# ScalarE's relu ahead of its copies of message parts, and VectorE's load of group numbers ahead of its last part, in the sorted part of a graph network's first layer

## The edit

In ScalarE's list, `hidden(n + 2)` (the relu) moves ahead of `parts(j + 1)` and `middle(j + 1)`. In VectorE's list, the load of the group numbers for the next segment moves from the start of that segment to between `row_sums` and `last_part` of this one; the check of the table and the steps come right behind `subtract_mean`, now for segment j+1 at the end of the turn of j.

```diff
@@ ScalarE, sorted0 @@
                 if more(j, 3):
                     deviation(n + 3, 1 - b)
+                if more(j, 2):
+                    hidden(n + 2)
                 if more(j, 1):
                     parts(j + 1, 1 - b)
                     middle(j + 1, 1 - b)
-                if more(j, 2):
-                    hidden(n + 2)
@@ VectorE @@
-            def sorted0(j, b, i):
-                n = j + FS
-                groups = groups_of(mybir.EngineType.DVE, j)
+            def seen_steps(j, groups):
 
                 seen = (groups[1] & (P - CHUNK)) + CHUNK
                 dve.wait_ge(table_loaded, dve.snap(seen.with_bounds(min_val=CHUNK, max_val=P - CHUNK)))
                 dve.sem_inc(table_seen, 1)
                 steps(j, groups)
+
+            def sorted0(j, b, i):
+
+                n = j + FS
                 if more(j, 3):
                     variance(n + 3, 1 - b)
                 if more(j, 1):
...
                 if more(j, 4):
                     row_sums(n + 4, b, i + 2 + FS // 2)
                 if more(j, 1):
+                    groups = groups_of(mybir.EngineType.DVE, j + 1)
                     last_part(j + 1, 1 - b)
                 if more(j, 4):
                     subtract_mean(n + 4, b)
+                if more(j, 1):
+                    seen_steps(j + 1, groups)
             over_front(front)
             dve.wait_ge(sorted_ready, 1)
             centre(FS + 3, 1, FS // 2 + 1)
+            seen_steps(0, groups_of(mybir.EngineType.DVE, 0))
             over_sorted(dve, sorted0)
```

## The program it belongs to

```python
h = jnp.maximum(_layernorm(x), 0.0)
# first layer, over edges (src, dst)
pair_emb = jnp.concatenate([h[src], h[dst]], axis=-1)
hid = jax.nn.relu(pair_emb @ W1 + b1)
interaction = hid @ W2 + b2
gated = interaction * jax.nn.sigmoid(interaction @ Wg + bg)
summed = jax.ops.segment_sum(gated, src, num_segments=N)
x = x + summed / jnp.maximum(counts, 1.0)[:, None]
# second layer: relational sums over h[src], by dst and edge type; not touched
```

## Baseline

| what | value |
|---|---|
| median of 3 runs | 2764.88 us |
| the profiled execution: time, span | 2757.49 us, 2755.7 us |
| busy, share of the span: PE, DVE, ACT, POOL | 72%, 65%, 37%, 53% |
| 800 to 1000 us (sorted part): busy PE, DVE, ACT, POOL | 148.52, 140.67, 104.76, 137.73 us |
| same stretch: granted clock of TensorE | 0.90 |
| adds to the node table in the sorted part (L1326) | 170, median 424 ns, from 591.3 to 1392.1 us |

### Profiler output for the unedited kernel

The page is one execution under the profiler, slowest core; times in us unless marked ns, Lnnn a source line. Parts: engine busy times, 40 slices in busy tenths (PEclk is TensorE's granted clock), DMA queues, the critical chain, the costliest instruction groups (busy, mean ns, idle before and its releaser), DMA issues.

```text
span 2755.7 us, 72892 instructions
## 1 busy us (share of the span) xinstructions
PE 1997.1 (72%) x22372; PEld 1592.0 (58%) x22373; DVE 1783.2 (65%) x4138; ACT 1012.2 (37%) x1975; POOL 1458.3 (53%) x1390
## 2 busy tenths in 40 slices
PE   4566665337777777777766789988898888888880
PEld 1334443225666666656644567777777777777770
DVE  6989877337677677777689945555555555555545
ACT  1227876225555555554434522222222212111110
POOL 5678878866666666676357644333333333332300
PEclk7777877569889899898967689999989989888975
DMA  5222222152011111111046521111111100000019
GB/s 223 34 33 36 37 37 36 25 156 79 23 24 24 23 23 24 23 24 23 13 156 203 189 54 36 35 35 30 33 29 29 29 29 27 28 26 27 25 35 341
DMA packets 150568, 159.58 MB, mean 58 GB/s; under 512 B 41466, under 2 KB 117386, under 8 KB 150506
## 3 DMA queue, kind: packets, MB, share of 16 engines
q1 hardware_dynamic: 82728, 90.94, 10.3%
q0 software_dynamic: 52608, 42.08, 8.5%
q10 hardware_dynamic: 15170, 25.85, 2.5%
HBM read 103.85 MB, written 54.91 MB: 58 GB/s over the span
## 4 chain that ended last, share of the span: by engine, by line
PE 39%; DVE 19%; issue 17%; POOL 10%; DVEq 8%; DMA 5%; ACT 1%; SPq 0%; ACTq 0%; POOLq 0%
PE p_out L911 13%; PE p_sum L934 12%; PE p_sum L845 8%; POOL rows L531 5%; POOL message_sums L542 4%; PE coefficients L902 4%; DVE edge_stats L1170 2%; DVEq L1326 2%; DMA message_sums<-tile_sums,sum_rows 2%; DVE weighted L1336 2%; DVEq L1404 2%; DVE edge_stats L1155 1%; DVE node_table L1326 1%; DVE cen L1089 1%; DVE node_table L1183 1%
## 5 line engine op out<-in xcount | busy, mean ns | idle before, releaser
L579 POOL DMA_INDIRECT rows<-h_rows,gather_rows x392 | 370.0, 944 | 676.3 <-PE p_tr L895 573.9
L531 POOL DMA_INDIRECT rows<-in_x,sorted_gather_rows x576 | 557.8, 968 | 246.9 <-issue 169.5
L845 PE MATMUL p_sum<-msg_hi,weighted 128*128 128x65 bf16 x2704 | 396.9, 214 | 178.4 <-DVE node_table L1326 115.1
L934 PE MATMUL p_sum<-msg_hi,same 128*128 128x64 bf16 x2344 | 362.0, 211 | 125.2 <-issue 86.3
L845 PEld LDWEIGHTS p_sum<-msg_hi,weighted 128*128 x2704 | 281.5, 104 | 214.8 <-issue 208.2
L845 PE MATMUL p_sum<-msg_mid,weighted 128*128 128x64 bf16 x2704 | 397.4, 211 | 0.0
L845 PE MATMUL p_sum<-msg_lo,weighted 128*128 128x64 bf16 x2704 | 396.5, 207 | 0.0
L911 PEld LDWEIGHTS p_out<-wpair,weighted 128*128 128x128 f32 x3136 | 378.3, 198 | 18.3 <-issue 5.7
L1398 DVE TENSOR_TENSOR weighted<-coefficients,hT 128x2048 f32<-128x2048 f32 x98 | 224.6, 2292 | 246.2 <-PE coefficients L902 242.4
L911 PE MATMUL p_out<-wpair,weighted 128*128 128x64 f32 x3136 | 372.3, 279 | 1.2 <-ACT msg_lo L718 1.2
L934 PE MATMUL p_sum<-msg_mid,same 128*128 128x64 bf16 x2344 | 360.4, 206 | 0.0
(11 more groups left out here) (211 smaller groups left out, 3800.4 us busy)
## 6 DMA issues: line engine op xcount, KB each, us to landing
segment_types<-in_edge_type SPq DMA_DIRECT2D x97, 192.0 KB, 2.7
message_sums<-weighted ACTq DMA_DIRECT2D x13, 980.0 KB, 15.4
node_table<-message_sums SPq DMA_DIRECT2D x6, 2080.0 KB
x_rows<-weighted SPq DMA_DIRECT2D x48, 256.0 KB
h_rows<-hb SPq DMA_DIRECT2D x48, 256.0 KB
weighted<-x_rows SPq DMA_DIRECT2D x48, 256.0 KB
out<-weighted ACTq DMA_DIRECT2D x48, 256.0 KB
rows<-in_x,sorted_gather_rows POOLq DMA_INDIRECT x576
```

What stands on the lines that cost most here:

```text
L531: pool.indirect_dma_start(out=rows[b][:, u, e, :], out_offset=None, in_=x[:, :], in_offset=bass.IndirectOffsetOnAxis(ap=place, axis=0)).th ...
L579: pool.indirect_dma_start(out=rows1[b][:, u, :], out_offset=None, in_=h1_dram[:, :], in_offset=bass.IndirectOffsetOnAxis(ap=gidx[:, 0, t:t ...
L845: m = mm(step_sum[:, ds(half, 1), r, 0:w].rearrange("p k w -> p (k w)"), hot[:, ds(half, 1), at:at + P].rearrange("p k n -> p (k n)"), par ...
L934: m = mm(step1[:, ds(half, 1), r, :].rearrange("p k w -> p (k w)"), hot1[:, ds(half, 1), at:at + P].rearrange("p k n -> p (k n)"), part[b] ...
```

## Forecast, written ahead of the run

The prediction took the chain of waits through VectorE's list, once per sorted segment, as the bound. A relu delay of 2.25 us less 0.35 us won, by 70 segments, adds 133 us: 2895 us, range 2855 to 2930 us.

## On the chip

Change in run time: +3.9%.

The kernel became slower: 2876.77 us (median of 4 runs, 2875.27 to 2880.09) against 2767.55 us for the kernel before, run on the same chip in the same rounds. The ratio is 1.0392, with a 95% interval of 1.0371 to 1.0413, or about 109 us.

The account below looks back on a forecast made before the run.

Parts of the forecast that it names:

- Direction and place: In the sorted part, a delayed subtraction delays the whole segment, so the kernel gets slower; chance of slower 0.92.
- The relu's delay: In ScalarE's list, the relu placed first waits for the hidden matmul and holds back the first part: 2.25 us per segment.
- The load's gain: In VectorE's list, the 0.51 us load runs under the row sums: 0.35 us per segment won, about 25 us.
- No absorption by VectorE's idle time ahead of the adds: VectorE's 145.7 us idle before the adds doesn't absorb the delay, since TensorE's steps move back too.
- The other side: Hidden matmul mostly ends early enough, or idle time swallows the delay; load's 25 us remain: about 2740 us; chance of faster 0.04.
- The sum: Over the sorted part, relu's delay less the load's gain: 1.9 us per segment, by 70 segments 133 us slower.

## Review

### Why the prediction was right or wrong

The main cause: ScalarE works its list in order, and with the relu ahead of its copies, the first of each message's three bf16 parts is copied only behind the relu, which waits for the hidden matmul, and TensorE issues that matmul only behind all steps of the segment. VectorE, which takes the first part off the message, then stood idle 2.03 us per segment at that subtraction (137.8 us in 68 turns; 0.5 us before). With the relu alone moved, the kernel took 2932.84 us, 5.91% more than before. With the whole change, but the relu fed from a tile that is ready early (the hidden layer is left out by that), it took 2710.06 us, as much as with the load alone moved (2712.95 us); with the relu fed in the same way but placed last, 2706.54 us. So the loss hangs on that wait, and the new order costs nothing without it.

- Direction and place, slower in the sorted part: right. The stretch from the first to the last add to the node table grew from 800.8 to 914.0 us, of a span that grew by 122.6 us.
- The relu's delay, taken as 2.25 us per segment for 70 segments, 157 us: right in mechanism and near in size. The stretch of the adds was 969.1 us with the relu alone moved, against 800.8 us: 168.3 / 72 = 2.34 us. Of this, 144.1 / 68 = 2.12 us is VectorE's wait for the first part. Another 0.17 us is idle time ahead of the adds, where VectorE waits for TensorE's sums (157.4 us in all against 145.7 us before). Why those sums come later was not isolated; TensorE's slower clock is a candidate, as its median matmul of the second part takes 242 ns with the relu alone moved and 198 ns before. That 2.25 us came so near was partly luck. It was taken between 2.0 and 2.4 us; the delay of 2.65 us in the segment read, less 0.21 us since the relu's mean wait was shorter than in that segment, is 2.44 us, and no row gave the 2.0 us.
- The load's gain, taken as 0.35 us per segment, 25 us in all: this is the term that was mis-sized. Moved alone, the load made the kernel 1.98% faster (2712.95 us), and the stretch of the adds 60.3 us shorter, 0.84 us per segment. Two things were off. First, the prediction let 0.15 us of the load hold up the last of the three parts. The trace has none of it: from the start of the row sums to the start of the last part is 0.60 us both before (721.08 to 721.68) and after (715.14 to 715.74). Second, it counted only the 0.51 us of the load. Behind the load the sequencer still computes the bound for the check of the table, sets up the loop and issues the first hots (VectorE's one-hot matrices). Before, all of that came late as well. These rows are of the kernel before:

```profile
708.99 0.68 DVE L1160 SCALAR_TENSOR_TENSOR cen<-edge_stats,rows 128x512 f32<-128x512 f32 x1
710.21 1.54 DVE L1336 TENSOR_SCALAR weighted<-iota,group_base,sorted_source 128x512 f16 x4 [0.55 <-issue]
```

The first hots began 1.22 us after the centring began, and 1.57 us in the segment before (698.33 to 699.90). After the change it is 0.60 us (716.07 to 716.67): the set-up runs under the centring. The Trainium skill, "Advanced Engine Details and Errata", section "Sequencer Loop", says that a sequencer pushes engine instructions into a queue and starts a control instruction itself, and that other engine instructions can be queued meanwhile. The trace agrees: the load's record starts at 714.91, while the row sums issued ahead of it start only at 715.14.
- No absorption by VectorE's idle time ahead of the adds: right. That time went from 145.7 to 158.7 us in a stretch of 68 turns each.
- The other side, about 2740 us by the load's gain alone: it did not come about, since the relu waited for its matmul in all 68 turns after, not in some.
- The sum: 157 us less 25 us was forecast as some 130 us, and 109 us was measured (ratio 1.0392). The halves measured alone, 168 us and -52 us, give 116 us. So the load's gain was 27 us larger than forecast and the relu's loss 11 us larger, two misses that partly cancel. The last 7 us are within what the runs scatter.

### What to carry to other kernels

On an engine that works its list in order, an operation put first hands its own wait to all behind it: ask not how long the operation is (0.68 us here) but when its input arrives, and whose list that input stands last in. A register load and the scalar arithmetic behind it are best issued where engine work is already queued, well ahead of the instruction that needs them, and their worth is the whole gap ahead of that instruction (0.84 us per segment here) and not the load alone (0.51 us). Moving the producer early isn't free either: with the hidden matmul ahead of the steps, TensorE itself waited for ScalarE's copy of the matmul's input (54.7 us in 68 turns), and the kernel took 2780.17 us, 70 us more than with the wait taken away.

### What the runs showed of the hardware that was not expected

TensorE's granted clock differed between these kernels, though each segment gives it the same work. Here are rows from 620 us to near the end of the sorted part, first before, then after, then with the load alone (time in the stretch, TensorE's busy time, and so on; granted clock, DMA share and GB/s last):

```profile
620.00:1380.00 760.00, 565.78 (x8608) 465.37 (x8606) 534.16 (x1335) 393.77 (x605) 493.88 (x513) 0.90 0.12 28
```

```profile
620.00:1480.00 860.00, 579.85 (x8520) 481.94 (x8517) 540.31 (x1325) 377.62 (x601) 489.13 (x515) 0.81 0.12 24
```

```profile
620.00:1300.00 680.00, 529.90 (x8327) 432.13 (x8326) 520.73 (x1298) 386.90 (x591) 494.59 (x512) 0.98 0.15 31
```

A mean of 0.81 is a mixture of stretches at 2.4 GHz and at 1.2 GHz; with the load alone nearly all of it is at 2.4 GHz. TensorE's idle time per segment (the stretch less its busy time, over the segments in it) is about 2.8, 4.1 and 2.3 us in these three: the more it idles, the lower the mean. The Trainium skill, "TensorE: Matmul & The Clock Gate", section "What's actually happening", puts it so: "the default state is throttled, and activity releases the throttle". The trace agrees in direction for these three kernels. But idle time alone does not settle it. The next two rows are with the whole change and the hidden matmul ahead of the steps, and then with the relu put last again as well:

```profile
620.00:1360.00 740.00, 569.85 (x8218) 433.27 (x8216) 514.84 (x1281) 364.52 (x583) 493.41 (x512) 0.86 0.13 27
```

```profile
620.00:1440.00 820.00, 622.58 (x8268) 472.38 (x8268) 522.38 (x1295) 378.91 (x590) 488.72 (x512) 0.76 0.12 24
```

TensorE idles about 2.6 us per segment in the first, yet its mean of 0.86 is below the 0.90 of the kernel before, which idles 2.8 us. It idles about 3.0 us in the second, yet its mean of 0.76 is below the 0.81 of the kernel after, which idles 4.1 us. So something beside the idle time decides, and no run here isolates what, nor how much of the 109 us is the clock's. What the clock costs a single operation can be read: the hidden matmul of two instructions took 1.06 us right behind a segment's steps, at a granted clock of 1.00. It took 1.97 us, at 0.50, when it was issued ahead of the steps, behind a pause of 0.69 us.
